# A recurrence layer inside a four-layer kernel: a second buffer for the first residual, VectorE's scans ahead of the feed-forward mix, and the output projection inside the feed-forward

### Which function is being tuned?

```python
def _L1_attn_ref(x, ...):                      # C = 128, FFN = 512
    xn = layer_norm(x, ln1_g, ln1_b)
    xx = token_shift(xn)
    xk = xn * att_mix_k + xx * (1.0 - att_mix_k)      # xv, xr alike
    k = xk @ Wk.T; v = xv @ Wv.T; sr = sigmoid(xr @ Wr.T)
    rwkv = sr * wkv(time_decay, time_first, k, v)     # a scan over the tokens
    x = x + rwkv @ Wo.T                               # the first residual, x1 in the kernel
    xn2 = layer_norm(x, ln2_g, ln2_b)
    xx2 = token_shift(xn2)
    xk2 = xn2 * ffn_mix_k + xx2 * (1.0 - ffn_mix_k)   # the feed-forward mix; xr2 alike
    kf = square(relu(xk2 @ Wk_ffn.T))
    return x + sigmoid(xr2 @ Wr_ffn.T) * (kf @ Wv_ffn.T)
```

### What does the change do?

`x1` becomes two buffers used in turn, and the area boundaries in SBUF move by 2 KB. On TensorE, `project_x1(b + 1)` moves from behind the k projection of b + 2 to a place inside `ffn(b)`, ahead of the last quarter of the second feed-forward matmul. On VectorE, `mix2(b)` moves behind the norm's moments of b - 1 and behind the whole `recurrence(b + 1)`, and `add_ffn(b)` moves behind the input moments of b + 3 and the first residual and moments of b + 1. ScalarE's and GpSimd's programs are unchanged.

```diff
-    x1 = late("x1", [P, TILES, C])
+    x1 = [late(f"x1_{i}", [P, TILES, C]) for i in range(2)]
...
-        def ffn(b):
+        def ffn(b, after):
             pe.wait_ge(mixed2, 2 * b + 2)
...
                     pe.matmul(f_bank[f % 2][:, :], w["wk_ffn"][:, f * P:(f + 1) * P], xk2[:, :],
                               start=True, stop=True).then_inc(f_done, 1)
+                if f == FCH + LAG - 1 and after >= 1:
+                    project_x1(b + 1)
                 if f >= LAG:
                     pe.wait_ge(square_done, b * FCH + f - LAG + 1)
...
-            ffn(b)
+            ffn(b, after)
             if after >= 2:
                 first.move_x(pe, b + 2)
                 project_k(b + 2)
-            if after >= 1:
-                project_x1(b + 1)
             if after >= 2:
                 project_vr(b + 2)
...
         def add_x1(b):
-            if b >= 1:
-
-                dve.wait_ge(out3_done, 2 * b)
+            if b >= 2:
+                dve.wait_ge(out3_done, 2 * (b - 1))
             dve.wait_ge(x1_projected, b + 1)
...
             if after >= 1:
                 subtract_top(b + 1)
                 clip(b + 1, 0)
                 clip(b + 1, 1)
-            mix2(b)
             if b >= 1:
                 moments_3(b - 1)
             if after >= 2:
                 first.second_variance(dve, b + 2)
             if after >= 1:
                 recurrence(b + 1)
+            mix2(b)
+            if after >= 1:
                 output(b + 1)
...
-            add_ffn(b)
             if after >= 3:
                 first.take_moments(dve, b + 3)
             if after >= 1:
                 moments_1(b + 1)
+            add_ffn(b)
...
-        middle, right = free + 62 * 1024, free + 103 * 1024
+        middle, right = free + 64 * 1024, free + 105 * 1024
```

More of the change, by code:

```diff
@@ L2075, in add_x1 @@
         def add_x1(b):
-            if b >= 1:
-                dve.wait_ge(out3_done, 2 * b)
+            if b >= 2:
+                dve.wait_ge(out3_done, 2 * (b - 1))
             dve.wait_ge(x1_projected, b + 1)
-            dve.scalar_tensor_tensor(out=x1[:, :, :], in0=tiles(x1_bank[:, :]), scalar=0.5,
+            dve.scalar_tensor_tensor(out=x1[b % 2][:, :, :], in0=tiles(x1_bank[:, :]), scalar=0.5,
                                      in1=xs[:, bass.ds(4 * b, TILES), :], op0=ALU.mult, op1=ALU.add)\
@@ L2100, in add_ffn @@
             dve.scalar_tensor_tensor(out=out3[b % 2][:, :, :], in0=tiles(kv_gated[:, :]), scalar=0.5,
-                                     in1=x1[:, :, :], op0=ALU.mult, op1=ALU.add).then_inc(out3_done, 1)
+                                     in1=x1[b % 2][:, :, :], op0=ALU.mult, op1=ALU.add).then_inc(out3_done, 1)
         def moments_1(b):
@@ L2107, in moments_1 @@
             dve.wait_ge(x1_done, b + 1)
-            norm_1.take_moments(dve, b, lambda t: x1[:, t, :])
+            norm_1.take_moments(dve, b, lambda t: x1[b % 2][:, t, :])
         def moments_3(b):
@@ L2117, in body @@
                 scan_top(b + 1)
-            norm_1.apply(dve, b, lambda t: xhat2[:, t, :], lambda t: x1[:, t, :], xhat2_done)
+            norm_1.apply(dve, b, lambda t: xhat2[:, t, :], lambda t: x1[b % 2][:, t, :], xhat2_done)
             if after >= 1:
```

### Where does the old version spend its time?

One profiled execution on the slowest core, in us unless ns is written; L12 is line 12 of the kernel. 1 busy time (PEld: TensorE's weight loads), 2 busy tenths in 40 slices (PEclk: granted clock), 3 DMA queues, 4 the chain that ended last, 5 costly groups with the idle time before them and its releaser, 6 DMA issues.

```text
span 853.4 us, 16106 instructions
## 1 busy us (share of the span) xinstructions
PE 699.8 (82%) x5728; PEld 520.6 (61%) x5728; DVE 671.2 (79%) x1802; ACT 472.1 (55%) x939; POOL 462.3 (54%) x487
## 2 busy tenths in 40 slices
PE   3878898969776878888748888887679999999994
PEld 1456666657655667777435544565457777877773
DVE  5547787867784888888779999888568998898983
ACT  4434655644544434443636666666446667777664
POOL 7534565545474465656634455545254566565554
PEclk9679999999998999999979999888579999999997
DMA  5423532383101012113000000000035245534440
GB/s 150 94 42 71 111 71 57 80 168 60 23 5 39 23 62 79 51 52 99 2 0 1 0 1 1 1 1 0 1 125 203 108 142 194 181 125 156 156 179 25
DMA packets 42272, 62.73 MB, mean 74 GB/s; under 512 B 8072, under 2 KB 33816, under 8 KB 39120
## 3 DMA queue, kind: packets, MB, share of 16 engines
q1 hardware_dynamic: 31072, 57.69, 23.0%
q10 hardware_dynamic: 11120, 4.03, 2.3%
HBM read 46.24 MB, written 2.47 MB: 57 GB/s over the span
## 4 chain that ended last, share of the span: by engine, by line
PE 30%; DVE 29%; POOL 14%; issue 12%; ACT 6%; DMA 6%; SPq 2%; ACTq 0%; POOLq 0%; DVEq 0%
DMA at_q_rows<-at_max_partsT 5%; PE bank L1486 5%; POOL re_weighed_low L1356 5%; DVE sw_gated L1197 2%; PE bank L531 2%; PE bank L899 2%; PE bank L901 2%; PE bank L900 2%; PE bank L500 2%; PE bank L505 2%; DVE at_neg_max L640 2%; PE bank L547 2%; DVE sw_hidden L1207 2%; SPq L247 2%; PE bank L480 2%
## 5 line engine op out<-in xcount | busy, mean ns | idle before, releaser
L288 POOL TENSOR_SCALAR_AFFINE_SELECT at_probs<-at_probs 128x512 f32<-128x512 f32 x128 | 81.1, 635 | 110.6 <-ACT at_probs L396 109.7
L640 DVE TENSOR_REDUCE at_neg_max<-bank 128x4 f32<-128x512 f32 x128 | 85.9, 685 | 59.3 <-PE bank L505 58.0
L1356 POOL TENSOR_TENSOR re_weighed_low<-re_weighed,re_weighed_high 128x512 fp32r<-128x512 f32 x64 | 86.2, 1346 | 85.1 <-ACT re_weighed_high L1419 75.0
L396 ACT ACTIVATE at_probs<-bank 128x512 f32<-128x512 f32 x128 | 75.9, 594 | 88.2 <-PE bank L531 86.1
L1545 DVE SCALAR_TENSOR_TENSOR re_weighed<-bank,b,re_coefs 128x512 f32<-128x512 f32 x120 | 87.7, 743 | 16.5 <-PE bank L901 14.0
L1419 ACT ACTIVATE re_weighed_high<-re_weighed 128x512 fp32r<-128x512 f32 x128 | 77.6, 627 | 19.6 <-DVE re_weighed L1545 10.3
L1414 ACT ACTIVATE re_weighed<-re_weighed 128x512 f32<-128x512 f32 x64 | 40.3, 629 | 46.8 <-DVE re_weighed L1545 46.8
L1048 POOL TENSOR_TENSOR sw_weighed<-sw_hidden,sw_coefs 128x512 f32<-128x512 f32 x32 | 41.1, 1284 | 45.0 <-DVE sw_hidden L1207 44.8
L531 PE MATMUL bank<-at_q_rows,at_k_rows 128*128 128x128 bf16 x512 | 50.6, 224 | 14.7 <-DMA at_q_rows<-at_max_partsT 12.8
L1352 DVE SCALAR_TENSOR_TENSOR re_weighed_low<-re_weighed,re_weighed_high 128x512 fp32r<-128x512 f32 x64 | 61.8, 966 | 0.0
L500 PE MATMUL bank<-at_mask,ident_bf 128*128 128x512 bf16 x128 | 51.9, 405 | 10.4 <-DVE at_neg_max L640 10.2
(11 more groups left out here) (302 smaller groups left out, 1967.2 us busy)
## 6 DMA issues: line engine op xcount, KB each, us to landing
re_coefs<-rer_coefs_kept SPq DMA_DIRECT2D x24, 1280.0 KB, 7.1
sw_coefs<-swr_coefs_kept SPq DMA_DIRECT2D x64, 128.0 KB, 2.9
at_q_rows<-at_q SPq DMA_DIRECT2D x42, 128.0 KB
at_k_rows<-at_k SPq DMA_DIRECT2D x42, 128.0 KB
out<-x_tokens SPq DMA_DIRECT2D x8, 256.0 KB, 2.5
w<-in_L_ffn_eW ACTq DMA_DIRECT2D x2, 960.0 KB
at_q_rows<-at_q SPq DMA_DIRECT2D x12, 64.0 KB
at_k_rows<-at_k SPq DMA_DIRECT2D x12, 64.0 KB
```

The source lines that it names most:

```text
L288: pool.affine_select(out=slot, in_=slot, compare_op=ALU.is_ge, fill=0.0, base=0, pattern=[[0, GROUP], [1, P]], channel_multiplier=-1)\
L396: act.activation(probs[:, n % PROBS, :], key_bank[u % 2][:, :], ACT.Exp, scale=SCALE)\
L640: dve.tensor_reduce(neg_max[:, t, g * GROUP:(g + 1) * GROUP], score_bank[u % 2][:, :].rearrange("p (j k) -> p j k", k=P), AX.X, ALU.max, n ...
L1356: low = engine.tensor_tensor(weighed_low[:, s, :], weighed[:, i % HIDDEN, :], weighed_high[:, s, :].bitcast(FP32), ALU.subtract)
```

### How long did it take before?

| | |
|---|---|
| median of 3 runs | 855.36 us (853.26 to 855.81) |
| profiled execution | 855.16 us, span 853.4 us, 16106 instructions |
| whole span: PE, DVE, ACT, POOL busy | 82%, 79%, 55%, 54% |
| 425.00 to 600.00 us (175.00 us, most of the recurrence layer) | PE 136.31, DVE 156.31, ACT 105.59, POOL 85.15 us busy; granted clock 0.90 of full speed |
| start of the operation that writes `gated`, first and last sequence | 434.4 and 596.8 us |

### Did it help?

Run time went up by 4.1%.

The changed kernel took 890.08 us (median of 4 runs, 888.5 to 891.02) against 855.59 us for the kernel before (853.26 to 856.25): a ratio of 1.0408, 95% interval [1.0388, 1.0429]. It is 34.5 us slower; 871 us was forecast.

The account below looks back on a forecast made before the run. VectorE, nearly full, left at most about 1.35 us per body; a loop through TensorE and ScalarE would grow by 3.5 less up to 1.0, about 2.6 us, 16 us over six bodies: 871 us, between 861 and 880.

Parts of the forecast that it names:

- What bounds the kernel: Recurrence layer: VectorE is busy 21.72 of 23.07 us per body, so filling every gap saves at most about 1.35 us.
- The order of TensorE's work: TensorE's queue in the recurrence layer: everything follows `gated`, whose projection precedes the feed-forward's last quarter; about 2.6 us net per body.
- 4.2 us of work newly behind `gated`: On TensorE and ScalarE: last quarter 0.95, transposes about 0.6, ScalarE's move 0.78, k projection about 1.9 us.
- 0.70 us of slack: ScalarE's idle time before xn2T, taken as the loop's slack; with it the loop grows by about 3.5 us.
- up to 1.0 us of recovered gaps: VectorE: scans and the reciprocal's wait get out of the way, taking up to 1.0 us off the loop's growth.
- the feed-forward would start about 4 us later: TensorE's feed-forward: the mix stands behind `now_v`, which needs the last exponentials, so the start moves about 4 us.
- The loop that was predicted: Over one body, from `gated` through TensorE's projections and ScalarE to the next `gated`: about 2.6 us net longer.
- The six bodies and the sign: Six recurrence bodies project for a later sequence and lose 6 x 2.6 = 16 us; chance of slower 0.86.
- The second x1 buffer and the later add_ffn: VectorE: the second buffer only permits add_ffn behind the moments, which is the same VectorE time.
- A reading that was off: Old order in the recurrence layer: the mix is done before the gate is projected; no size given.

### Why was the prediction wrong?

**The main cause.** The feed-forward mix was put behind the recurrence on VectorE, and so behind the exponentials and two scans of the next sequence. TensorE, which had begun the feed-forward 6.87 us after the end of an r projection (484.23 to 491.10), now begins it 11.48 us after (501.47 to 512.95), and every projection stands behind the feed-forward in its program order. ScalarE in turn waits for the r projection before it produces what the exponentials need. That closes a loop over one body: 28.39 us from one r projection's end to the next, against 23.02 us before. Of the 5.4 us more, 4.6 lie ahead of the feed-forward and 0.8 in the stretch from its start to the r projection. `gated`, the output of the recurrence, is written once per sequence; the six intervals from its second to its last write took 173.0 us against 139.8 before, which is 33.2 of the 35.9 us by which the profiled span grew. With the mix moved alone, nothing else changed, the kernel took 893.1 us against 852.99; with the mix and the projection of `gated` both put back in the changed kernel it took 856.58 us against 855.11.

**What bounds the kernel: right.** The prediction said that VectorE, busy for 21.72 of 23.07 us, left at most 1.35 us per body to gain, and that the danger was a loop through TensorE and ScalarE. VectorE's busy time stayed (21.75 us) while the body grew to 28.39.

**The order of TensorE's work: half right, and this is the step that failed.** The prediction said that everything on TensorE would follow `gated`, because its projection now stands ahead of the last quarter of the feed-forward: 4.2 us of work newly behind `gated`, less 0.70 us of slack and up to 1.0 us of recovered gaps, 2.6 us per body. In the changed kernel `gated` was ready at 518.14 and TensorE came to its projection only at 521.18. The wait it had paid was for the mix: 41.5 us over the layer, where before there was none. The prediction had seen that the feed-forward would start about 4 us later (4.6 us, reckoned from the r projection) and then gave this no term of its own, as if it were hidden behind `gated`. It followed one loop to its end and not the other, from the r projection over the exponentials, the scans and the mix back to the r projection; the longest loop sets the time. In the chain after, its pieces are 0.60 + 1.53 + 0.67 + 1.22 + 1.05 us for ScalarE and 1.23 + 0.59 + 2.07 + 0.58 + 1.04 + 0.76 us for VectorE, 11.3 us between r projection and feed-forward. It could be added up before: in the old timeline the same operations take 2.13 us (tanh_r and x apply, 484.27 to 486.40), 3.04 us (xn2T to the first exponentials, 487.10 to 490.14), 4.53 us (the scans and `now_v`, 491.45 to 495.98) and 1.47 us (the mix, 488.11 to 489.58), 11.2 us in all against the 6.87 us of that time.

**The loop that was predicted exists, but not where it was looked for.** With all of the change but the late mix, TensorE stopped 4.55 us for `gated` in front of the projection, just as described, and the kernel took 887.19 us. Even there the size was too small: the six intervals were 34.2 us longer than before (174.0 against 139.8), 5.7 per body, not 2.6.

**What was mis-sized in both: the clock.** The sum took TensorE's durations from the rows before, at whatever clock they had run. In the changed kernel TensorE had no work for 6.40 us behind the gate, and then the granted clock was 0.50 (1.2 GHz, the lower of its two levels) for 2.05 us and 0.61 on average for the next 2.60 us, inside the loop. With TensorE kept busy by seven spare matmuls the feed-forward ran at 1.00, the six intervals fell from 173.0 to 165.6 us and the kernel took 883.77 us. The Trainium skill, page "TensorE: Matmul & The Clock Gate", Part 1 ("The HAM clock gate"), says that the array runs at 1.2 GHz when it has been idle and at 2.4 GHz once it has been kept busy. The trace agrees: 0.50 behind the idle stretch of 6.40 us, 1.00 behind the spare matmuls.

The 7.4 us by which the intervals fell are a lower bound for what the clock cost, because the spare matmuls ended too late: the feed-forward began 0.96 us after the mix, against 0.05 us without them. The first six passes of the feed-forward took 4.30 to 5.49 us in the changed kernel (4.93 on average in the six bodies) and 2.83 us behind the spare matmuls, 2.1 us less. By this estimate about 13 of the 33.2 us belong to the clock behind that wait and about 20 to the order.

In the kernel with the early mix the low clock lies behind the wait for `gated`: the projection, the last quarter, the transposes and the k projection took 2.07, 1.71, 0.87 and 3.79 us in the chain of one body, where the changed kernel has 0.89, 0.89, 0.45 and 1.98. These 4.2 us are more than the 3.1 us per body that the prediction lacked there; no run filled that wait, so this share is an estimate.

The low stretch was not new in kind: in the kernel before it lay in the gate matmuls (3.38 us there, 2.05 us at full clock after the change), so part of what the feed-forward lost the gate, which is not in the chain after, had gained in some bodies. The length of a wait does not tell the clock behind it by itself: before, the gate behind waits of 1.78 and 0.87 us took 2.05 us in one body (511.00) and 3.78 us in the next (533.88).

**The six bodies and the sign: right.** The prediction gave the loss to the six bodies that project for a later sequence. The interval from the first to the second `gated` grew by only 0.8 us, and the other six by 5.5 us on average.

**The second x1 buffer and the later add_ffn: right by themselves.** Alone they gave a ratio of 1.0019 [0.9999, 1.0039]. The prediction called the second buffer only a permission, and so it was. Together with the late mix and the projection at its old place, though, add_ffn's 1.4 us stood on the chain, and that kernel took 898.99 us, where the late mix alone, with add_ffn early, took 893.1 us.

**The two moves are not independent.** Given the late mix, the projection inside the feed-forward saves time (890.08 us at a ratio of 1.0408, against 898.99 us at 1.0536 with it put back), since TensorE is late and `gated` is ready; this holds with add_ffn late, and with add_ffn early it was not measured. Given the early mix it costs about 31 us (887.19 us, a ratio of 1.039 to the kernel before, against 856.58 us and 1.0019 with both put back). The prediction blamed the move which, in this kernel, was the helpful one.

**A reading that was off, without consequence.** The prediction has the mix done before the gate is projected; in the old timeline the gate's matmuls began at 487.93 us and the mix at 488.11. The mix only ended first, at 489.58 against 491.31.

That the loop closes over ScalarE's program order is read from the chain and supported by one run: with tanh_r moved behind the exponentials the six intervals took 164.4 instead of 173.0 us, though the whole kernel, at 887.01 us, gained too little to be told from the scatter.

### What carries over to other kernels?

In a software pipeline of in-order engines, an operation moved on one engine shifts all that stands behind its consumer on another; write down every loop from a stage of one body to the same stage of the next, add its durations, and take the longest, not the first that looks alarming. A new wait of TensorE inside such a loop can cost more than its length: here the first six passes behind it took 4.93 us on average, and 2.83 us where spare matmuls had filled the wait. A filled gap on the busiest engine is worth at most the gap (here 1.35 us per body), while work that feeds TensorE should be issued as soon as its input is there. The Trainium skill, page "Perfetto Trace Analysis", section "Optimization Strategy", advises to find the gaps on the engine one optimizes for and to make what blocks it start sooner; here the mix had its input at 504.30 us, within 2.82 us in which VectorE idled, and TensorE waited for it until 512.95.

### What did the runs show of the hardware?

- A wait in front of TensorE cost more than its length. After 4.55 us without work, with the early mix and the projection in the feed-forward, eight passes of the projection took 2.07 us and the eight of the last quarter 1.92 us, at a granted clock of 0.50, against 1.06 us each at 1.00; the clock was still 0.51 in the stretch from 522.64 to 526.40.
- Seven matmuls whose result nobody reads made the kernel faster: 883.77 us, and a ratio to before of 1.0355 [1.0328, 1.0382] against 1.0408 [1.0388, 1.0429] without them.
- The same scan of 512 elements on VectorE took 1.23 us in one body (536.82) and 2.07 us in another (508.43) of the changed kernel; in the slow one GpSimd's addition beside it took 2.06 us. Where the scan was fast, GpSimd's product beside it was slow, 2.05 us against 1.26. Which of the two took longer changes from body to body, so one body's durations are not those of all. Why is not shown.
